# One layer of gated attention with experts: no meetings of the engines between the passes, all shared pieces in the last drain

## The edit

The meetings behind the two passes and ahead of the routed stage go, and waits on single semaphores stand in their place. xt and vt of a pass's first block are reloaded in the last `step_a`. `mix` is parted in `gate` and `blend`, and two gates go before the first blend. The drain has 6, 6, 6 and 14 pieces in place of 7, 7, 7 and 7, and none are left behind it. The first four pieces' rows are loaded in the last step but one of `step_b`, and the shared weights are split there. The weights of the first expert are loaded and split, and `blank` is cleared, within the drain. The tiles of SBUF are put in another order, so that xs lies over tiles that are dead by then. Shortened:

```diff
@@ -241,16 +243,15 @@
-        def meet(eng, name, n):
+        def meet(eng, name):
             eng.drain().then_inc(ph[name], 1)
             for other in ph:
                 if other != name:
-                    eng.wait_ge(ph[other], n)
+                    eng.wait_ge(ph[other], 1)
         LAG = 4
-        TAIL = (7, 7, 7, 7)
-        NTAIL = sum(TAIL)
+        TAIL = (6, 6, 6, 14)
@@ -258,7 +259,6 @@
             last_a(0)
-            meet(eng, name, 2)
             first_b(0)
@@ -267,20 +267,18 @@
             last_a(1)
-            meet(eng, name, 3)
             first_b(1)
             for m in range(NB):
                 step_b(NB + m, m, stages(m))
             for m in range(NB, NB + LAG):
                 step_tail(NB + m, m, stages(m), list(range(sum(TAIL[:m - NB]), sum(TAIL[:m - NB + 1]))))
             last_b()
-            meet(eng, name, 4)
         def stages(m):
             return [0 <= m - s < NB for s in range(LAG + 1)]
-        LAST = NTAIL - 1
+        LAST = NC - 1
@@ -338,6 +336,13 @@
                     next_x(g + 3)
+                if m == NB - 1:
+                    g0 = g - m
+                    sp.wait_ge(p_v, g * TB)
+                    sp.wait_ge(p_kv, g * TB)
+                    sp.wait_ge(st_xt[0], (g + 1) * 8)
+                    sp.wait_ge(st_vt[0], (g + 1) * 8)
+                    load_v(g0)
                 store_v(g)
@@ -348,10 +353,8 @@
                 sp.wait_ge(p_kv, (b + 1) * (NB * TB))
-                for q in range(2):
-                    sp.wait_ge(st_xt[q], (b + 1) * (8 * NB))
-                    sp.wait_ge(st_vt[q], (b + 1) * (8 * NB))
-                load_v(b * NB)
+                sp.wait_ge(st_xt[1], (b + 1) * (8 * NB))
+                sp.wait_ge(st_vt[1], (b + 1) * (8 * NB))
@@ -393,7 +396,10 @@
                 if g == NBLK - 2:
+                    sp.wait_ge(p_lo, (NB + 1) * KH)
                     load_w((sw1, sw3, sw2))
+                    for n in range(GC):
+                        load_c(n)
                 if g == NB - 2:
@@ -410,11 +416,9 @@
             def step_tail(g, m, on, sh):
-                if m == NB:
-                    sp.wait_ge(p_lo, NBLK * KH)
-                    for n in range(GC):
-                        sp.wait_ge(st_xf[n // 2 % NRB], 16 * (n // 2 // NRB + 1))
-                        load_c(n)
+                if m == NB + 1:
+                    sp.wait_ge(d_wl, 1)
+                    load_w((w1[0], w3[0], w2[0]))
                 if on[3]:
@@ -426,16 +430,9 @@
             def last_b():
-                store_z(LAST)
                 sp.wait_ge(st_x2, NBLK * 16)
-                for q in range(NRB):
-                    sp.wait_ge(st_xf[q], 16 * len(range(q, NBLK, NRB)))
             attention(sp, "sp", first_a, step_a, last_a, first_b, step_b, step_both, step_tail, last_b)
-            for n in range(NTAIL, NC):
-                load_c(n)
-            load_w((w1[0], w3[0], w2[0]))
@@ -446,8 +443,8 @@
                 load_g(0, c, c)
-            for n in range(NTAIL, NC):
-                store_z(n)
+            store_z(LAST)
+            sp.wait_ge(st_edge, 16 * (E // 8))
@@ -585,16 +582,18 @@
                     weigh_rows(g - 1)
-                if on[3]:
-                    scatter(g - 4, 0)
-                    scatter(g - 4, 1)
+                if m == NB + 1:
+                    pool.wait_ge(p_lo, NBLK * KH)
+                    nc.gpsimd.memset(blank[:, :, :], 0.0).then_inc(s_blank, 1)
+                    pool.wait_ge(s_blank, 1)
+                    nc.gpsimd.memset(blank[:, :, D:D + 1].bitcast(I32), NONE).then_inc(s_blank, 1)
+                scatter(g - 4, 0)
+                scatter(g - 4, 1)
             def last_b():
                 pass
             attention(pool, "pool", first_a, step_a, last_a, first_b, step_b, step_both, step_tail, last_b)
-            scatter(NBLK - 1, 0)
-            scatter(NBLK - 1, 1)
@@ -850,6 +846,8 @@
                     x_out(NB, 0)
+                if g == NBLK - 1:
+                    e_high(0, 0, 0)
                 if on[4]:
@@ -868,6 +866,8 @@
                 out_rows(g, on[1])
+                if g == NBLK - 2:
+                    split_w(0, 0)
                 if g == NB - 1:
@@ -891,17 +891,14 @@
             def step_tail(g, m, on, sh):
-                if m == NB:
-                    split_w(0, 0)
-                    e_high(0, 0, 0)
                 if on[3]:
                     roots(g, on)
                 shared(sh[0])
                 if on[3]:
                     scales(1, g)
                     norm_3(g - 3)
+                turn(g - 4, 6)
                 shared(sh[1])
-                turn(g - 4, 6)
                 if on[2]:
@@ -910,8 +907,11 @@
                     shared(n)
+                if m == NB + 2:
+                    split_w(1, 1)
             def last_b():
+                e_high(NC, 0, 0)
                 plain(LAST, 3)
@@ -929,16 +929,6 @@
                 ins.then_inc(a_eo, 1)
-            e_high(NTAIL, 0, 0)
-            for n in range(NTAIL, NC):
-                e_high(n + 1, (n + 1) % 2, (n + 1) % 2)
-                silu(n, n % 2, 2 + n % 2)
-                h_high(n, n % 2)
-                if n > NTAIL:
-                    plain(n - 1, 6 + (n - 1) % 2)
-                else:
-                    split_w(1, 1)
@@ -949,9 +939,7 @@
                         weighted(c - 1, i, first)
-                    elif first:
-                        plain(NC - 1, 6 + (NC - 1) % 2)
-                    else:
+                    elif not first:
                         weighted(2 * NCH - 1, i - 1, False)
@@ -1386,41 +1378,31 @@
                     stats_1(g - 1)
-                if m == NB:
-                    split_w(0, 0)
-                    e_low(0, 0, 0)
                 shared(sh[0])
                 if on[3]:
                     scales(1, g)
                 shared(sh[1])
-                shared(sh[2])
                 less_max(g - 4, routing, 6, 0)
                 groups(g - 4, routing)
-                shared(sh[3])
+                shared(sh[2])
                 experts(routing)
                 weights(g - 4)
                 if on[2]:
                     add_x(g - 2, on[3])
+                shared(sh[3])
                 shared(sh[4])
-                shared(sh[5])
                 slots(g - 4, 7, 0)
                 if g - 4 == NBLK - 1:
                     empties()
-                for n in sh[6:]:
+                for n in sh[5:]:
                     shared(n)
+                if m == NB + 2:
+                    split_w(1, 1)
             def last_b():
-                pass
+                e_low(NC, 0, 0)
             attention(dve, "dve", first_a, step_a, last_a, first_b, step_b, step_both, step_tail, last_b)
-            e_low(NTAIL, 0, 0)
-            for n in range(NTAIL, NC):
-                e_low(n + 1, (n + 1) % 2, (n + 1) % 2)
-                product(n, n % 2, 4 + n % 2)
-                h_low(n, n % 2)
-                if n == NTAIL:
-                    split_w(1, 1)
@@ -1618,21 +1610,29 @@
-            def mix(g, c, has_prev):
+            def gate(g, c, has_prev):
                 if c == 0:
                     pe.wait_ge(ld_xt[g % 2], (g // 2) * 16 + 16)
                 if has_prev or c >= 2:
                     pe.wait_ge(a_gs, g * KH + (c - 1))
+                elif c == 0:
+                    pe.wait_ge(a_v, (g + NB) * TB)
                 for k in range(KD):
                     ins = nc.tensor.matmul(bank[c % 2][:, :], wg[:, k, c * P:(c + 1) * P], xt[g % 2][:, k, :],
                                            start=(k == 0), stop=(k == KD - 1))
                 ins.then_inc(p_g, 1)
+            def blend(g, c, has_prev):
                 if c == 0:
                     pe.wait_ge(ld_vt[g % 2], (g // 2) * 16 + 16)
                 if has_prev or c >= 2:
                     pe.wait_ge(d_og, g * KH + (c - 1))
+                elif c == 0:
+                    pe.wait_ge(d_kvl, g // NB + 1)
+                    pe.wait_ge(d_at, g + NB)
+                    pe.wait_ge(d_lql, g + NB)
                 m, mix_ = g % NB, bank[2 + c % 2]
@@ -1697,15 +1697,22 @@
             def step_b(g, m, on):
-                mix(g, 0, on[1])
-                mix(g, 1, on[1])
+                gate(g, 0, on[1])
+                gate(g, 1, on[1])
+                blend(g, 0, on[1])
+                blend(g, 1, on[1])
                 if on[4]:
                     pe.wait_ge(a_yo, g * 2)
                     turn_xf(g - 4, 4)
-                mix(g, 2, on[1])
+                gate(g, 2, on[1])
+                blend(g, 2, on[1])
                 if on[4]:
                     logits(g - 4, 6, 0)
-                mix(g, 3, on[1])
+                gate(g, 3, on[1])
+                blend(g, 3, on[1])
+                if g == NBLK - 1:
+                    pe.wait_ge(a_gs, NBLK * KH)
+                    turn_e(0, 0, xs[0], lambda: shared_in(0))
                 if g == NB - 1:
@@ -1735,53 +1742,23 @@
```

(77 more changed lines are left out.)

## The program it belongs to

```python
x = x + _layernorm(attn(_layernorm(x)))
x = x + _layernorm(ffn(_layernorm(x)))

# attn, n = 4096 rows a batch
qk = silu(x @ Wqk.T + bqk); v = silu(x @ Wv.T + bv)
quad_q, lin_q, quad_k, lin_k = rope(qk[..., None, :] * gamma + beta)
quad_out = relu(quad_q @ quad_k.T / 64 + bias) ** 2 @ v      # within groups of 64
lin_out = lin_q @ (lin_k.T @ v / n)                          # over the whole batch
out = layernorm((silu(x @ Wg.T + bg) * (quad_out + lin_out)) @ Wo.T + bo)

# ffn, N = 8192 rows, E = 32, K = 4, cap = 1280
w, idx = gate(xf, wg)                      # top 4 of the 4 best of 8 groups
dest = where(pos < cap, fe * cap + pos, E * cap)   # place of a row in its expert's list
h = silu(xe @ w1) * (xe @ w3)
y = scatter_add(h @ w2 * buf_w)
z = silu(xf @ sw1) * (xf @ sw3) @ sw2      # shared expert, all rows
return y + z
```

## Where the time went without the edit

| what | value |
|---|---|
| device time, median of 3 | 1865.61 us (1865.35 to 1868.85) |
| profiled execution's own time | 1868.7 us |
| its span | 1866.9 us |
| TensorE (PE) busy | 1609.8 us, 86% |
| VectorE (DVE) busy | 997.6 us, 53% |
| ScalarE (ACT) busy | 917.1 us, 49% |
| GpSimd (POOL) busy | 966.2 us, 52% |
| TensorE's share of the chain that ended last | 76% |

### Profiler output for the unedited kernel

The page is one execution under the profiler, slowest core; times in us unless marked ns, Lnnn a source line. Parts: engine busy times, 40 slices in busy tenths (PEclk is TensorE's granted clock), DMA queues, the critical chain, the costliest instruction groups (busy, mean ns, idle before and its releaser), DMA issues.

```text
span 1866.9 us, 30368 instructions
## 1 busy us (share of the span) xinstructions
PE 1609.8 (86%) x11005; PEld 1396.5 (75%) x11005; DVE 997.6 (53%) x3036; ACT 917.1 (49%) x1693; POOL 966.2 (52%) x730
## 2 busy tenths in 40 slices
PE   3799999957599999868984999999999999999930
PEld 2555577644354677668984999999999999999930
DVE  3544146866653148865651555555555555555547
ACT  1343146544432256645641555555555555555545
POOL 0442012775466224743344577677777777777630
PEclk7799999968799999988996999999999999999975
DMA  3232324533434334534434566776687756667556
GB/s 116 83 132 91 141 91 169 202 135 131 149 142 154 147 128 146 181 122 154 140 123 143 145 148 158 173 181 150 163 179 183 172 160 152 164 160 165 120 143 248
DMA packets 176373, 279.14 MB, mean 150 GB/s; under 512 B 38460, under 2 KB 123880, under 8 KB 170590
## 3 DMA queue, kind: packets, MB, share of 16 engines
q1 hardware_dynamic: 107664, 194.96, 31.4%
q0 software_dynamic: 63168, 73.94, 18.8%
q10 hardware_dynamic: 5392, 8.29, 1.6%
HBM read 144.47 MB, written 186.52 MB: 177 GB/s over the span
## 4 chain that ended last, share of the span: by engine, by line
PE 76%; DVE 9%; ACT 6%; DMA 3%; POOL 2%; issue 2%; SPq 0%; POOLq 0%; ACTq 0%; DVEq 0%
PE bank L1490 13%; PE bank L1492 13%; PE bank L1491 13%; PE bank L1541 6%; PE bank L1629 5%; PE bank L1674 5%; PE bank L1574 4%; PE bank L1520 3%; PE bank L1642 3%; ACT yt L971 2%; PE bank L1511 2%; PE bank L1661 1%; DVE x2r L1454 1%; DVE st L1036 1%; PE bank L1531 1%
## 5 line engine op out<-in xcount | busy, mean ns | idle before, releaser
L632 POOL DMA_INDIRECT y_d<-eo,sx x320 | 503.2, 1572 | 241.8 <-ACT eo L929 129.0
L1490 PE MATMUL bank<-eh,wh 128*128 128x256 f32 x1536 | 454.7, 296 | 0.6 <-DVE el L1142 0.6
L1492 PE MATMUL bank<-eh,wl 128*128 128x256 f32 x1536 | 439.1, 286 | 0.0
L1491 PE MATMUL bank<-el,wh 128*128 128x256 f32 x1536 | 438.8, 286 | 0.0
L498 POOL DMA_INDIRECT xe_d<-row,dsti x256 | 266.2, 1040 | 178.3 <-issue 72.4
L1490 PEld LDWEIGHTS bank<-eh,wh 128*128 128x128 f32 x1536 | 298.9, 195 | 1.0 <-DVE el L1142 1.0
L1491 PEld LDWEIGHTS bank<-el,wh 128*128 128x128 f32 x1536 | 299.2, 195 | 0.0
L1492 PEld LDWEIGHTS bank<-eh,wl 128*128 128x128 f32 x1536 | 298.4, 194 | 0.0
L1147 DVE TENSOR_TENSOR hf<-bank,sa 128x512 f32<-128x512 f32 x192 | 132.2, 689 | 187.3 <-ACT sa L736 187.3
L736 ACT ACTIVATE sa<-bank 128x512 f32<-128x512 f32 x192 | 114.6, 597 | 225.0 <-PE bank L1492 225.0
L1490 PE MATMUL bank<-wh,hh 128*128 128x256 f32 x768 | 217.6, 283 | 3.1 <-DVE hl L1152 3.1
(11 more groups left out here) (200 smaller groups left out, 2897.4 us busy)
## 6 DMA issues: line engine op xcount, KB each, us to landing
xg<-xe_d SPq DMA_DIRECT2D x160, 289.0 KB, 3.1
wld<-in_w SPq DMA_DIRECT2D x96, 256.0 KB, 4.7
vt_d<-vt SPq DMA_DIRECT2D x16, 1024.0 KB, 3.9
vt<-vt_d SPq DMA_DIRECT2D x16, 1024.0 KB, 7.2
xa<-in_x SPq DMA_DIRECT2D x16, 512.0 KB, 4.0
xt_d<-xt SPq DMA_DIRECT2D x16, 512.0 KB, 3.3
xt<-xt_d SPq DMA_DIRECT2D x16, 512.0 KB, 5.8
xb<-in_x SPq DMA_DIRECT2D x16, 512.0 KB, 5.5
```

What stands on the lines that cost most here:

```text
L632: pool.indirect_dma_start(y_d, bass.IndirectOffsetOnAxis(ap=sx[buf][:, t, 0:1], axis=0), eo[buf][:, t, :], None, bounds_check=NT - 1, oob_ ...
L1490: nc.tensor.matmul(dst_, ah, bh, start=start, stop=False, **kw)
L1491: nc.tensor.matmul(dst_, ah, bl, start=False, stop=False, **kw)
L1492: return nc.tensor.matmul(dst_, al, bh, start=False, stop=stop, **kw)
```

## Timing with the edit

Run time went down by 1.7%.

| | before | after |
|---|---|---|
| device time, median | 1866.77 us (1865.35 to 1868.85, 4 runs) | 1834.06 us (1833.53 to 1835.48, 4 runs) |
| ratio, 95% interval | | 0.9826 (0.9812 to 0.9841) |
| span of the profiled execution | 1866.9 us | 1832.3 us |
| TensorE busy | 1609.8 us | 1606.3 us |

The account below looks back on a forecast made before the run. TensorE was taken to bound the kernel (86% of the span), so its idle time counts. Terms 12 + 12 + 21 - 4 = 41 us, plus some 6 us, made 47 us: 1819 us, 8 times in 10 between 1806 and 1835.

Parts of the forecast that it names:

- what the early split of the shared weights costs: In the steps ahead of the drain: splits lengthen two steps and, with six-piece drain steps hiding routing less, give back 4 us.
- what the early rows give: Before the drain: xs loaded two blocks early removes TensorE's wait for the first xs rows, part of the 14.5 us term.
- 21 us on this wait: Before the routed stage: nine pieces after the last count fill nearly all of TensorE's 25.6 us wait for xg.
- The way to a slower time that it feared: In the drain: VectorE and ScalarE pace it, slot copies take twice their 21 us; about 1871 us; slower 0.03.
- the size of 12 us: At the ends of both passes: earlier reload of xt and vt, covered by gate products, saves about 6 us each.
- the 14.5 that the forecast counted: Waits for first xs rows before the drain and behind the last meeting: 14.5 us go, less a few; 12 us summed.
- 4 us of the wait for the routed stage's first rows: Before the routed stage: of the 25.6 us wait for xg, perhaps 4 us stay.
- 6 us on the two pieces that had run behind that wait: After the xg wait: the two last pieces that ran there and the clock lost in it give some 6 us.

## Afterwards

### Why the gain came, and why it was smaller than forecast

The kernel is 32.7 us faster, 1834.1 us against 1866.8; the forecast was 47 us and 1819 us. The direction and the main cause were right. Two terms of the sum were missized: what the early split of the shared weights costs, by 7.5 us, and what the early rows give, by about 6 us. That is nearly the 14.3 us that are missing, as far as terms that overlap can be added.

**Main cause of the gain: the last block's copies start earlier and nine pieces hide them.** The routed stage can't start until GpSimd has copied the last block's rows to the experts' lists. Before, the slots it needs were there at 967.4 us but it began the copies only behind the meeting of all engines, at 974.5 us, and the routed stage's first rows came at 1020.5 us, 25.6 us after TensorE had run dry. Now the last count of the routing comes 23.5 us sooner within the drain, most of it the 19.0 us of four pieces of the shared expert that moved behind it, the copies start at 945.7 us, and TensorE waits 6.5 us. With the copies alone held back until the pieces were through, all else as changed, the kernel took 1872.5 us against 1834.1 and the wait was 45.3 us; they then started at 985.4 us, later than before the change, so this shows the need and not the size. With three pieces moved back ahead of the count it took 1843.8 us and the wait was 19.0 us. The forecast put 21 us on this wait and it shrank by 19.1; that step stood. The way to a slower time that it feared, copies that take twice their 21 us beside the pieces, did not come: the 16 copies ran from 945.7 to 966.3 us.

**The meetings behind the two passes: the size of 12 us nearly right, the reading of it wrong.** The forecast took the whole 5.76 us of the reload at each end of a pass as TensorE's idle time. TensorE stood 3.8 and 3.7 us, as the gate products ran beside the load of vt. What is left, 1.7 to 1.8 us at each, is its clock: right behind the idle time the granted clock was 0.67 over 5.1 us (1.2 GHz in part, 2.4 in the rest), and the products there took longer. With the meeting put back, in an execution where the clock did not fall at the first end, 3.8 us were lost there and no more. By the traces, from the key-value sum to the first output products, the change took away 5.6 us at the first end and 5.5 us at the second, and 12.5 us in all up to the last step of the second pass. That the idle time and the clock add up to about the length of the load is luck. Putting both meetings and the reloads behind them back cost 8.4 us in the timed runs, little above the 7.6 us of waits alone.

**What the early split gives back: forecast 4 us, measured 11.5 us. This is the step that failed most.** The forecast said that the splits ahead "lengthen two steps" and, with the shorter drain steps, give back 4 us. It named their length and no wait for their load. But the shared expert's weights were asked for in the very step whose end splits them, behind a store that waits for that step's x2b (stored at 754.86 us, weights asked for at 755.83 us). ScalarE stood 6.85 us for them with the next gates behind it, and TensorE waited 8.6 us for the gates; behind that wait its granted clock was 0.53 for 5.8 us, which made the next products slower. One step grew by 12.2 us, as much as both meetings had won, and the drain started no sooner than before (VectorE's first statistics at 795.86 against 795.74 us). With the weights loaded one step earlier and nothing else changed the kernel took 1822.6 us, 11.5 us less.

**The wait of 10.2 us for the first pieces' rows: forecast as nearly all recovered, measured as 1.5 us.** Before the drain TensorE had waited for the rows (xs) of the first piece of the shared expert. The wait ended at 797 us, but VectorE had statistics of three blocks to do until 801 us and split the first piece only at 802.7 us. In the changed kernel the first piece is turned at 778.1 us, 19 us sooner, and the second at 787.9 us, but the third waits for VectorE until 802.8 us, 6 us sooner than before (808.9 us), and by the eleventh both kernels are level. With the rows loaded late again the kernel took 1835.6 us against 1834.1, which is no more than the runs' spread; this was tried only while the weights still came late. The wait for the rows hid another behind it, for VectorE. The other 4.3 us of the 14.5 that the forecast counted stood behind the last meeting and did go.

**The last 6.5 us.** The forecast left 4 us of the wait for the routed stage's first rows and laid them to the path through GpSimd. By the chain the load of the rows was held by SyncE's queue, behind the store of the last piece but one. Issued 6.2 us sooner, the load took 8.84 in place of 4.90 us, and the time did not move (1835.0 us). So neither the store nor the path through GpSimd accounts for these 6.5 us alone; what a load free of both the store and the fills would give was not tried.

The forecast put 6 us on the two pieces that had run behind that wait and on the clock lost in it; from the first rows to the end the traces show 5.5 us less.

### What to carry to other kernels

When a meeting of all engines is taken away, look for the engine with the longest serial chain behind it (here 46 us of copies, fills and loads, 974.5 to 1020.5 us) and move independent work behind that chain's start; the cost of the two meetings behind the passes, 8.4 us, was the smaller part. Work moved ahead into a step takes its place in the engine's order with its load: issue the load a step before, or everything behind it waits as well. And before a wait is counted as recoverable, see when the next consumer's other inputs are ready: here the end of 10 us of waiting for rows measured as 1.5.

### What the runs showed that was not expected

The same 289 KB load of list rows took 8.60 to 8.84 us in the four kernels that issued it at about the time that the first list was filled, beside the other fills, and 4.82 to 6.52 us in the four that issued it some us later; the time won by asking sooner went into the transfer.

TensorE's granted clock over the first 47 us was 0.78 before and 1.00 after, with 15.2 and 15.0 us of work there; the end of the first pass came 1.3 us later, not sooner, so this difference gave nothing to the result. The changed kernel with the weights loaded a step earlier had 0.79 there, and was the fastest of all.
